# A two-layer graph network on one core: PE's sums into nodes go by turns to the lower and the upper 64 PSUM partitions, and the running sums are kept as two halves

## The chip, the core and the metric

The kernel runs on 1 core of one Trainium2 chip. The metric is the device time in microseconds (us) of one execution, the median of the runs shown. Its engines are TensorE (PE; the weight loads are listed as PEld), VectorE (DVE), ScalarE (ACT), GpSimd (POOL) and SyncE (SP), which only issues DMAs here. Each engine works its own queue in order and waits on semaphores for the others.

## The reference, cut to what matters

There are 12500 nodes with 64 features and 400000 edges sorted by destination `dst`. Both layers send a message along each edge and sum the messages of each destination node:

```python
h = maximum(layernorm(x), 0)
deg = segment_sum(1, dst);  norm = where(deg > 0, rsqrt(deg), 0)
agg = segment_sum((h * norm)[src] * edge_weight, dst)        # layer 0
x = x + (agg * norm) @ W0.T + b0
h = maximum(layernorm(x), 0)
aggr = segment_sum(relu(h[src] + edge_attr @ We + be), dst)  # layer 1
x = x + relu((h + aggr) @ W1 + b1) @ W2 + b2
```

All inputs and outputs are float32.

## The kernel before, in words

**Tiling.** The edges are cut into 125 rounds of 25 tiles of 128 edges; a round has five sections of five tiles. Because the edges are sorted, the destinations of one section lie in a window of 32 nodes that starts at a base which DVE reads from a table. The running sums `agg` lie in SBUF with the 64 features on partitions 0 to 63 and the nodes along the row (`agg[0:D, node]`).

**Gathers.** A row of the node table in DRAM is fetched for each edge. Most tiles are fetched by POOL, one indirect DMA per tile of 128 rows (`gather`, L548). POOL may start the gathers of section s of round i+1 once ACT has staged their indices (`stage_section`), which ACT does after PE has summed section s of round i (first layer) or after ACT's own work on it (second layer).

**The sums.** PE sums a section by five products (`window_sums`, L1384): the gathered rows [128 edges x 64] are the stationary operand, a one-hot matrix [128 edges x 32 nodes] that DVE made moves, and the five products accumulate in 64 partitions of one PSUM bank. DVE adds the result to `agg` (`add_window`, L1015). One float32 product shows in the trace as two records, so five products show as x10.

**The first layer** has two kinds of rounds at once. Rounds 0 to 62 are gathered by POOL as said. For rounds 63 to 124 no gather is made: DVE, ACT and PE sort the edges of a round by source cell (L1421, L1412, L1431) and PE picks rows out of a table held in SBUF (`find_rows`, L1435: 14 products in each of seven groups, whose outputs alternate between the two halves of the partitions of a bank). ACT weighs them (`weigh_rows`), and `sum_rows` (L1446) sums seven tiles per group into a window of 112 nodes, `round_p`, in 64 partitions; DVE adds it to `agg` once a round (`add_round`). The two kinds are woven into one loop of 62 rounds by an order written out by hand (`first_layer` on each engine); the beats 0 to 6 of a round are the seven groups. SP loads the row lists (`spread_rows`) and, when the last list of the last round is issued, sends for the kept features `x_back` (L466).

**The turn between the layers.** PE multiplies `agg` with the centred W0 in 20 groups of five products (L1540 to L1544, semaphore `mid_mm`; group n waits for DVE's work on group n-4), DVE adds them to `xres` (L1297) and normalizes; after every second group a tenth of the nodes, a chunk, goes through ACT's square, DVE's variance and `finish` (semaphore `own_ready`). POOL adds the edge bias to each ready chunk of the second layer's table (L557 to L562), SP stores it (`store_table(1)`), and when all ten chunks have landed POOL begins the second layer's gathers (L564). Meanwhile PE turns the new features (L1551) and ACT writes them into `agg[0:64]` (L750), so that the second layer's sums start from h. DVE, once the tenth chunk is ready, adds two things to the whole of `xres` (L975 and L976).

**The second layer** runs 125 rounds: PE transposes and multiplies the edge attributes (L1373, L1374, L1378, L1380), DVE adds the gathered rows, ACT applies relu, and `window_sums` sums the section. One tile of 25 is not gathered by POOL but looked up by PE (`look_up`, L1403), except in the first round. At the end PE multiplies `agg` with W1 (`first_product`, L1557) and W2.

**The start.** DVE counts degrees, ACT and PE turn the edge lists, which lie in the memory of `agg`; when that is done POOL clears `agg[0:64]` (L544). PE waits at first for all small parameter loads (`ld_par`, L1329).

The functions that the change touches, and their callers:

## Time and profile before

| | |
|---|---|
| median of 3 runs | 6222.11 us (6221.94 to 6222.55) |
| the profiled execution | 6226.52 us, its span 6224.7 us |
| PE busy | 4810.6 us (77%), PEld 3556.8 us (57%) |
| DVE, ACT, POOL busy | 3378.4 us (54%), 1632.7 us (26%), 4598.5 us (74%) |
| mean granted PE clock | 0.846 of 2.4 GHz |
| start of the first gather of layer 0, of layer 1 | 162.07 us, 2422.05 us |

The span runs from the first to the last instruction; the busy shares are averages over it. Matmuls are pipelined and their records overlap, so PE's busy time is not PE at its peak. A name such as `L549 POOL DMA_INDIRECT g<-table,stage` reads: line 549, engine POOL, the operation, output from inputs. Many DVE operations go through one helper and all have line 801. A time in brackets behind a row of the timeline is the engine's idle time before it and what ended it; "issue" is time in which the engine waited for nothing that the profile shows, and a wait for a POOL gather to land falls under it too.

### The profile page before, as it was taken

What the parts mean: (1) busy time and instruction counts of PE and PEld (TensorE: products, weight loads), DVE (VectorE), ACT (ScalarE), POOL (GpSimd) and SP (SyncE); (2) the same over time, 40 slices, a digit from 0 to 9 for tenths busy, and PEclk for the clock granted to TensorE, in tenths of its full rate; (3) what the DMA queues carried; (4) which work ended last, traced back from release to release, by engine and by line L of the source; (5) the groups of instructions that cost most, each with busy time, mean ns of one, the idle gap of its engine ahead of it and who ended that gap; (6) DMA issues with size and microseconds to landing.
All of it is one profiled execution on the core that took longest, in us unless ns stands there. A gap on an engine that the chain in (4) does not pass through costs nothing.

```text
span 6224.7 us, 135435 instructions
## 1 busy us (share of the span) xinstructions
PE 4810.6 (77%) x43171; PEld 3556.8 (57%) x43171; DVE 3378.4 (54%) x6766; ACT 1632.7 (26%) x6927; POOL 4598.5 (74%) x4652
## 2 busy tenths in 40 slices
PE   1588888888888886877777777777777777777777
PEld 1577777777778775544444444444444444444444
DVE  8788888888888876333333333333333333333332
ACT  4244444444444443111111111111111111111111
POOL 4777777777777774777777777777777777777774
PEclk7799999999999996888887788778888878878787
DMA  1323232232333331111111111111111111111111
GB/s 71 99 68 73 70 73 69 72 72 70 73 69 73 70 74 58 41 40 40 40 40 40 40 40 40 41 40 39 40 40 40 40 40 40 40 40 40 40 41 45
DMA packets 315883, 330.07 MB, mean 53 GB/s; under 512 B 99337, under 2 KB 238121, under 8 KB 315088
## 3 DMA queue, kind: packets, MB, share of 16 engines
q0 software_dynamic: 146432, 150.24, 13.1%
q1 hardware_dynamic: 169406, 179.26, 10.0%
q8 instruction: 24, 0.39, 0.0%
q14 instruction: 21, 0.17, 0.0%
HBM read 315.50 MB, written 13.63 MB: 53 GB/s over the span
## 4 chain that ended last, share of the span: by engine, by line
POOL 38%; issue 21%; PE 18%; DVE 14%; DVEq 4%; DMA 3%; ACT 2%; POOLq 1%; ACTq 0%; SPq 0%
POOL g L549 38%; PE ps L1421 5%; PE ps L1452 4%; PE ps L1442 3%; DVE xres L801 3%; PE ps L1386 3%; DVE rel_b L801 2%; DMA g<-table,stage 2%; DVE oh L801 2%; PE ps L1403 2%; DVE ea L833 1%; DVEq L1111 1%; DVE rows L1092 1%; DVE msg L801 1%; DVE xres L1050 1%
## 5 line engine op out<-in xcount | busy, mean ns | idle before, releaser
L549 POOL DMA_INDIRECT g<-table,stage x4576 | 4513.9, 986 | 1401.7 <-issue 1387.1
L1403 PE MATMUL ps<-rows 125*128 125x384 bf16 x6200 | 1443.1, 398 | 0.0
L1386 PE MATMUL ps<-oh,msg 128*64 128x32 f32 x6250 | 539.0, 239 | 837.6 <-ACT msg L769 836.5
L1386 PEld LDWEIGHTS ps<-oh,msg 128*64 128x64 f32 x6250 | 476.0, 156 | 993.4 <-issue 877.2
L769 ACT ACTIVATE msg<-msg 128x320 f32<-128x320 f32 x625 | 293.4, 469 | 2830.2 <-DVE msg L801 2830.2
L1403 PEld LDWEIGHTS ps<-rows 125*128 125x128 bf16 x6200 | 672.4, 115 | 587.3 <-issue 332.9
L801 DVE TENSOR_TENSOR msg<-ps,g 128x320 f32<-128x320 f32 x625 | 306.9, 491 | 1069.9 <-DMA g<-table,stage 1043.4
L801 DVE TENSOR_TENSOR agg<-agg,ps 64x32 f32 (+1 forms) x1002 | 185.5, 185 | 1141.4 <-PE ps L1386 905.0
L698 ACT ACTIVATE ea<-ps,rows 128x64 f32<-128x64 f32 x3038 | 661.4, 333 | 473.2 <-PE ps L1442 470.1
L1452 PE MATMUL ps<-rel_b,ea 128*64 128x112 f32 x6076 | 715.3, 273 | 90.3 <-ACT ea L698 88.7
L1452 PEld LDWEIGHTS ps<-rel_b,ea 128*64 128x64 f32 x6076 | 640.2, 147 | 101.4 <-ACT ea L698 96.3
L1442 PE MATMUL ps<-rows 128*64 128x64 f32 x12152 | 495.5, 236 | 118.8 <-DVE rows L1092 118.4
L801 DVE TENSOR_TENSOR oh<-ps,relw 128x160 f32<-128x160 f32 x940 | 303.3, 323 | 454.7 <-issue 442.3
L1378 PE MATMUL ps<-we_s,ea 128*128 128x256 f32 x1250 | 529.4, 511 | 0.5 <-ACT ea L758 0.5
L1442 PEld LDWEIGHTS ps<-rows 128*64 128x64 f32 x12152 | 441.2, 147 | 138.9 <-DVE rows L1092 129.8
L801 DVE TENSOR_TENSOR rows<-ps,group_id 125x896 bf16<-125x896 f32 x496 | 486.1, 980 | 0.0
L1421 PE MATMUL ps<-xres 128*98 128x128 f32 x3100 | 406.4, 281 | 28.3 <-DVE xres L801 19.7
L801 DVE TENSOR_TENSOR rel_b<-ps,rows 128x784 f32<-128x784 f32 x434 | 419.7, 967 | 3.8 <-PE ps L1452 3.8
L1421 PEld LDWEIGHTS ps<-xres 128*98 128x98 f32 x3100 | 356.6, 168 | 69.0 <-issue 48.3
L646 ACT CAST stage<-idx 128x5 int32 (+1 forms) x940 | 182.4, 195 | 762.9 <-PE ps L1386 761.4
L1380 PEld LDWEIGHTS ps<-we_s,ea 32*128 32x128 f32 x1250 | 221.6, 221 | 264.6 <-issue 264.6
L1386 PE MATMUL ps<-oh,g 128*64 128x32 f32 x3150 | 241.5, 226 | 127.4 <-issue 125.2
(167 smaller groups left out, 4571.1 us busy)
## 6 DMA issues: line engine op xcount, KB each, us to landing
rows<-cell_rows SPq DMA_DIRECT2D x434, 224.0 KB
g<-table,stage POOLq DMA_INDIRECT x4576
ea<-in_edge_attr_dram SPq DMA_DIRECT2D x625, 80.0 KB, 1.9
table<-rows SPq DMA_DIRECT2D x20, 312.5 KB
xres<-in_x_dram SPq DMA_DIRECT2D x1, 3125.0 KB
x_kept<-xres SPq DMA_DIRECT2D x1, 3125.0 KB
xres<-x_kept SPq DMA_DIRECT2D x1, 3125.0 KB
out_dram<-xres SPq DMA_DIRECT2D x10, 312.5 KB
```

The lines of the kernel that those rows point to most:

```text
L549: nc.gpsimd.indirect_dma_start(out=g[:, s, j, :], out_offset=None, in_=table_dram[L][:, :], in_offset=bass.IndirectOffsetOnAxis(ap=stage[: ...
L646: nc.scalar.copy(stage[:, s:s + 1, :], idx[:, one(i), s * TILES:(s + 1) * TILES]).then_inc(idx_staged, 1)
L698: last = nc.scalar.mul(found[:, g % 2, n, :], found_p(g)[:, n, :], slot_w[:, m:m + 1])
L769: nc.scalar.activation(msg[:, s, :, :], msg[:, s, :, :], ACT.Relu).then_inc(relued, 1)
L801: return nc.vector.tensor_tensor(o, a, b, op)
L1378: nc.tensor.matmul(mbank(s)[:, 0:(TILES - 1) * D], eaT[:, s % 2, 0, :], we_s[:, :, :].rearrange("p j d -> p (j d)"), start=True, stop=True)
L1380: last = nc.tensor.matmul(mbank(s)[:, (TILES - 1) * D:], eaT[0:ED, s % 2, 1, :], we_s[0:ED, 0, :], start=True, stop=True)
L1386: last = nc.tensor.matmul(to, rows_of[:, s, j, :], oh[:, s, j, :], start=(j == 0), stop=(j == TILES - 1))
L1403: last = nc.tensor.matmul(rows_p[h], hot[:, c, :], planes[:, 0:PARTS, k:k + Q4 // 2, :], start=(c == 0), stop=(c == NG - 1))
L1421: last = nc.tensor.matmul(cells_p, cell_f[:, s % RING, j, :], vals[:, s % RING, j, :, :].rearrange("p v q -> p (v q)"), start=(s == 0 and ...
L1442: last = nc.tensor.matmul(found_p(g)[h * POS:(h + 1) * POS, n, :], lo_oh[:, g % 3, n, h, :], tab[:, h * HALF + g * GT + n, :], start=True, ...
L1452: last = nc.tensor.matmul(round_p, found[:, g % 2, n, :], slot_oh[:, g % 2, n, :], start=(g == 0 and n == 0), stop=(g == NGRP - 1 and n == ...
```

## The change

1. `window_sums` and `sum_rows` send their products by turns to partitions 0 to 63 and 64 to 127 of the same PSUM columns: tile 0 to the lower half, tile 1 to the upper, and so on. Each half is an accumulation of its own.
2. `agg` is used on all 128 partitions: DVE's adds (`add_window`, `add_round`) take 128 rows in place of 64, in as many instructions, and POOL's first memset clears 128 rows.
3. What a node received is the sum of its two halves. The next product makes it: W0 and W1 are held twice, one copy per half of the partitions, and PE's products with `agg` contract over 128 rows in place of 64. For this `w0` and `w1` are loaded twice (two DMAs more on SP's queue ahead of the others, counted in `LOADS`), and the turn of `w0` is a product with 128 output rows.
4. Between the layers the upper half must be cleared again, since the second layer starts from h in the lower half. POOL does it ahead of the second layer's table: it waits until PE's 20 groups have all read `agg` (`mid_mm`), clears `agg[64:128]`, and waits for that before the first chunk. DVE waits for it (`half_zeroed`) after the tenth chunk, ahead of the two additions to `xres`.

The core of the diff:

```diff
-            nc.gpsimd.memset(agg[0:D, :], 0.0).then_inc(agg_zeroed, 1)
+            nc.gpsimd.memset(agg[:, :], 0.0).then_inc(agg_zeroed, 1)
...
             for L in range(2):
                 if L == 1:
 
+                    pool.wait_ge(mid_mm, NMG)
+                    nc.gpsimd.memset(agg[D:, :], 0.0).then_inc(half_zeroed, 1)
+                    pool.wait_ge(half_zeroed, 1)
                     pool.wait_ge(ld_par, 16 * LOADS)
                     for c in range(CH):
...
                     dve.wait_ge(own_ready, CH)
+                    dve.wait_ge(half_zeroed, 1)
...
-            nc.tensor.transpose(ps[0:D, 7, 0:D], w0_s[:, :], ident[0:D, 0:D]).then_inc(w0_tr, 1)
+            nc.tensor.matmul(ps[:, 7, 0:D], w0_s[:, :, :].rearrange("p h d -> p (h d)"), ident[0:D, 0:D], start=True, stop=True).then_inc(w0_tr, 1)
...
                 for j in range(TILES):
-                    last = nc.tensor.matmul(to, rows_of[:, s, j, :], oh[:, s, j, :], start=(j == 0), stop=(j == TILES - 1))
+                    h = j % 2
+                    last = nc.tensor.matmul(to[h * D:(h + 1) * D, :], rows_of[:, s, j, :], oh[:, s, j, :], start=(j < 2),
+                                            stop=(j >= TILES - 2))
...
                 for n in range(GT):
-                    last = nc.tensor.matmul(round_p, found[:, g % 2, n, :], slot_oh[:, g % 2, n, :],
-                                            start=(g == 0 and n == 0), stop=(g == NGRP - 1 and n == GT - 1))
+                    h = n % 2
+                    last = nc.tensor.matmul(round_p[h * D:(h + 1) * D, :], found[:, g % 2, n, :], slot_oh[:, g % 2, n, :],
+                                            start=(g == 0 and n < 2), stop=(g == NGRP - 1 and n >= GT - 2))
...
-                aggc = agg[0:D, 0:N].rearrange("f (p c) -> f c p", c=NC)
+                aggc = agg[:, 0:N].rearrange("f (p c) -> f c p", c=NC)
```

## Rows read from the trace of the kernel before

**Rows 1.** The page: granted clock by slice of the span; the chain by engine.

```profile
PEclk7799999999999996888887788778888878878787
...
POOL 38%; issue 21%; PE 18%; DVE 14%; DVEq 4%; DMA 3%; ACT 2%; POOLq 1%; ACTq 0%; SPq 0%
```

**Rows 2.** Groups, POOL's gathers, both layers: count, busy, mean ns, idle before.

```profile
L549 POOL DMA_INDIRECT g<-table,stage x1575 | 1678.5, 1066 | 480.9 <-issue 479.8 <-ACT stage L646 1.2
...
L549 POOL DMA_INDIRECT g<-table,stage x2997 | 2831.6, 945 | 919.6 <-issue 906.1 <-ACT stage L646 7.0 <-DMA table<-rows 6.4
```

**Rows 3.** Waits of PE in fifteen first-layer rounds: us in total, times, longest.

```profile
PE ps L1386 <- issue: 53.4, 17, 3.6
```

**Rows 4.** Timeline, one first-layer round: start, length, engine, line, operation, shapes, count.

```profile
1015.38 1.04 PE L1442 MATMUL ps<-rows 128*64 128x64 f32 x28
...
1016.24 1.51 PE L1452 MATMUL ps<-rel_b,ea 128*64 128x112 f32 x14
...
1025.71 0.77 PE L1386 MATMUL ps<-oh,g 128*64 128x32 f32 x10
```

**Rows 5.** Timeline, end of the first layer's rounds.

```profile
2319.60 1.17 POOL L549 DMA_INDIRECT g<-table,stage  x1 [0.30 <-issue]
...
2322.85 1.25 PE L1386 MATMUL ps<-oh,g 128*64 128x32 f32 x10 [3.14 <-issue]
...
2323.91 2.67 PE L1452 MATMUL ps<-rel_b,ea 128*64 128x112 f32 x13
...
2330.14 0.28 SPq L466 DMA_DIRECT2D xres<-x_kept  x1
...
2358.24 0.50 DVE L801 TENSOR_TENSOR msg<-ps,norm 125x325 f32<-125x325 f32 x1 [13.73 <-DMA xres<-x_kept]
```

**Rows 6.** Timeline, turn between the layers: PE and DVE, ACT, DVE again.

```profile
2358.79 36.97 PE L1542 MATMUL ps<-w0T,agg 64*125 64x65 f32 x160 [3.88 <-DVE msg L801]
...
2361.80 0.17 DVE L801 TENSOR_TENSOR mean<-mean,msg 125x5 f32<-125x5 f32 x1
...
2367.67 1.28 DVE L801 TENSOR_TENSOR mean<-mean,msg 125x5 f32<-125x5 f32 x1
...
2370.40 0.74 ACT L636 ACTIVATE rows<-xres 125x640 f32<-125x640 f32 x1 [3.90 <-DVE xres L801]
2375.36 0.74 ACT L636 ACTIVATE rows<-xres 125x640 f32<-125x640 f32 x1 [3.82 <-DVE xres L801]
...
2407.38 6.82 DVE L801 TENSOR_TENSOR xres<-xres,mean 125x6400 f32<-125x6400 f32 x1
2414.24 8.06 DVE L801 TENSOR_TENSOR xres<-xres,rows 125x6400 f32<-125x6400 f32 x1
```

**Rows 7.** Timeline, POOL alone: the memset near the start, and the turn.

```profile
93.74 10.76 POOL L544 MEMSET agg<- 64x12800 f32 x1 [2.32 <-ACT relw L621]
...
2402.15 1.53 POOL L560 TENSOR_TENSOR rows<-rows 125x640 f32<-125x640 f32 x1 [3.42 <-DVE rows L924]
2407.43 8.19 POOL L560 TENSOR_TENSOR rows<-rows 125x640 f32<-125x640 f32 x1 [1.46 <-DVE rows L924]
2422.05 1.08 POOL L549 DMA_INDIRECT g<-table,stage  x1 [6.43 <-DMA table<-rows]
```

**Rows 8.** Timeline, storing the first layer's table: the SP queue, and POOL after it.

```profile
133.66 15.07 SPq L440 DMA_DIRECT2D table<-rows  x10
...
161.18 0.16 POOL L566 MEMSET rows<- 128x64 f32 x1 [56.68 <-DMA table<-rows]
```

**Rows 9.** Timeline, start of the kernel: ACT's first copies out of PSUM.

```profile
75.53 6.01 ACT L621 COPY relw<-ps 128x500 f32<-128x500 f32 x7
```

**Rows 10.** Windows, L1542 alone: stretch, us, busy PE, PEld, granted clock, DMA share, GB/s.

```profile
2378.00:2382.00 4.00, 4.00 (x19) 4.00 (x19) 0.50 0.19 52
```

**Rows 11.** Timeline of PE in the second layer's loop: two sections' sums.

```profile
6116.21 1.25 PE L1386 MATMUL ps<-oh,msg 128*64 128x32 f32 x10 [3.38 <-ACT msg L769]
...
6124.17 0.77 PE L1386 MATMUL ps<-oh,msg 128*64 128x32 f32 x10
```

More of the change, by code:

```diff
@@ L49, in gnn_preln_two_layers @@
     MG = 5
-    LOADS = 2 + 3 + 2 + 2 + TILES - 1
+    LOADS = 4 + 3 + 2 + 2 + TILES - 1
     GROUP4 = 4
@@ L217, in gnn_preln_two_layers @@
         rstd = sb("rstd", [NP, NC])
-        w0_s = sb("w0_s", [D, D])
-        w0T = sb("w0T", [D, D + 1])
-        w1_s = sb("w1_s", [D, D])
+        w0_s = sb("w0_s", [D, 2, D])
+        w0T = sb("w0T", [2 * D, D + 1])
+        w1_s = sb("w1_s", [2 * D, D])
         w2_s = sb("w2_s", [2 * D, 2, D])
@@ L235, in win @@
         def win(s):
-            return ps[0:D, 7, s * WINDOW:(s + 1) * WINDOW]
+            return ps[:, 7, s * WINDOW:(s + 1) * WINDOW]
         iota_w = ps[:, 5, 0:DW]
@@ L241, in gnn_preln_two_layers @@
         turned = ps[:, 4, 0:2 * P].rearrange("p (v c) -> p v c", v=2)
-        round_p = ps[0:D, 3, 0:DW]
+        round_p = ps[:, 3, 0:DW]
         def first_win(s):
-            return ps[0:D, (7, 0)[s % 2], s * WINDOW:(s + 1) * WINDOW]
+            return ps[:, (7, 0)[s % 2], s * WINDOW:(s + 1) * WINDOW]
         def found_p(g):
@@ L395, in _ @@
             sp.dma_start(wgt_e, edge_rows(edge_weight)).then_inc(ld_wgt, 16)
-            sp.dma_start(w0_s[:, :], w0).then_inc(ld_par, 16)
-            sp.dma_start(w1_s[:, :], w1).then_inc(ld_par, 16)
+            for h in range(2):
+                sp.dma_start(w0_s[:, h, :], w0).then_inc(ld_par, 16)
+                sp.dma_start(w1_s[h * D:(h + 1) * D, :], w1).then_inc(ld_par, 16)
             for n, b in enumerate((b0, b2, be)):
```

8 lines of the change are left out of this document (4 added, 4 removed).

## The prediction

> **What bounds the kernel now.** I read first who is never idle, then who waits, then the turn between the layers. The chain of waits gives POOL 38%, issue 21% and PE only 18% of the span [rows 1]. The groups of POOL decide it. In the first layer 1575 gathers take 1678.5 us, and the idle time before them, 480.9 us, is the fixed 0.3 us of issue between two of them, with 1.2 us of waiting for ACT in all; together that is 2159.4 us, and the stretch from the first gather (162.07) to the end of the last (2320.77) is 2158.7 us [rows 2, 5]. So POOL never stands for PE or DVE in the first layer; a round lasts 25 x 1.371 = 34.3 us because POOL needs that for 25 gathers. The second layer is the same: 2997 gathers at 945 ns, with 919.6 us between them, 1.25 us each; 24 gathers make a round of 30.0 us. PE shows the other side: before its sums of the first layer it stands 53.4 us in fifteen rounds, 3.6 us a round, on a gather that has not landed [rows 3]. PE has slack where the change speeds it up. What is not covered by gathers are the start (162 us), the turn from the last gather of layer 0 (2320.77) to the first of layer 1 (2422.05), 101.3 us, and the end after the last gather.
>
> **The products by turns.** Steps of a stream at full clock: the seven-tile sum takes 1.51 us for 14 records, the five-tile sum 0.77 us for 10, both into one half; the row look-up, whose outputs already alternate between the halves, takes 1.04 us for 28 records, 37 ns each against 108 and 77 ns [rows 4]. If alternation lets the halves run beside each other, 14 records cost 8 (four products below, three above), 10 cost 6: 0.65 and 0.31 us less. At most that is 7 x 0.65 + 5 x 0.31 = 6.1 us a round, 378 us of PE time over 62 rounds, and 625 x 0.31 = 194 us in layer 1; at least it is nothing. All of it lies beside POOL's gathers, so in both loops I count it as 0; PE will only stand longer before its sums. DVE's adds keep their number and their row lengths and take 128 partitions instead of 64: 0. A gather is let go by ACT a round ahead, and POOL's waits for ACT (1.2 and 7.0 us [rows 2]) are all that earlier sums could give back, bound 8 us, taken as 0 since nearly all of it is the usual 0.3 us gap under another name.
>
> **The end of layer 0.** Here PE is on the path. The last gather ends at 2320.77, PE's last section (1.25 us) and the group behind it (2.67 us for 13 of 14 records) run at the low clock, DVE adds, marks rows, and SP sends for the kept features at 2330.14; they come at 2358.24, and DVE's work of the turn waits for them [rows 5]. By the same shares (6 of 10 and 8 of 14) PE saves 0.5 + 1.1 = 1.6 us. What PE does after 2330 stays hidden under the 28 us load.
>
> **The turn: the added wait.** Before, POOL added the bias to a chunk as soon as it was ready, 1.53 us each; nine of ten chunks were done and mostly stored when the last became ready, so that only the tenth was exposed: 2407.43 + 8.19 = 2415.62, and 6.43 us later the first gather [rows 7]. (It took 8.19 us because it stood behind DVE's addition of 6.82 us; DVE's second one took 8.06 us because it stood behind POOL [rows 6, 7].) Now POOL first waits for the 20 groups of PE. These end at 2358.79 + 36.97 = 2395.76, without a gap, at 4.62 us per chunk [rows 6]. Queued behind that wait on POOL are the memset, all ten chunks, their stores on SP and every gather of layer 1. Step by step, on the clock of before:
> - PE's groups end 2395.8. The memset is of 64 partitions x 12800, as the one at 93.74: 10.76 us [rows 7]; done 2406.6.
> - DVE, no longer held up by POOL's additions (1.28 against 0.17 us for the same add [rows 6]), has its tenth chunk ready by about 2400 and then waits for the same memset. So POOL's ten additions (15.4 us) and DVE's two (13.6 us) start together at 2406.7, and the rows show that they exclude each other. If they alternate as before, both of DVE's get in early: POOL ends at 2406.7 + 29.0 = 2435.7.
> - Chunks leave POOL every 1.54 us, but in layer 0 ten stores issued from 133.66 on had landed only at 161.18, 27.5 us, 2.75 each [rows 8]. With DVE's two additions ahead, the second chunk is ready about 2423.4; nine stores at 2.75 end at 2448.1. If the store kept up, the end would be 2435.7 + 6.4 = 2442.1. The burst of layer 0 is the nearer row; I take 2447.5.
> The first gather moves from 2422.05 to 2447.5: +25.5 us. PE's turns and ACT's copies into the lower half go on meanwhile and are hidden; the memset of the upper half needs nothing of theirs.
>
> One rule of the Trainium skill bears on this place (SBUF — State Buffer, section Who interferes with whom): a DVE instruction with two SBUF inputs contends with a GpSimd instruction that reads SBUF, and not with one that only writes. By it DVE's adds pass beside the memset, as in the steps above. If instead the memset shuts DVE out like POOL's additions do [rows 6], DVE's last two chunks (about 4 us) come after 2406.7, POOL starts with the chunks that are ready, and the same occupation gives 2406.7 + 29 + 2.5 = 2438.2, with the stores 2444.6 to 2446. The sum hardly depends on it.
>
> **The other edits.** The first memset clears 128 partitions instead of 64. By the row it takes 10.76 us again; were it twice that, POOL stands 56.68 us idle before its next work [rows 7, 8]. Two small DMAs more ahead of `ld_par`: ACT fetches PE's first results only at 75.53, when its own work ends [rows 9]; should PE come later than that, POOL's 56.68 us lie behind it too. The products with W0 and W1 contract over 128 rows with as many columns moved and loaded: 0, unless the clock answers (below). In layer 1's last section, low clock like the 1.25 us of [rows 11], 0.5 us less.
>
> **Sum.** +25.5 - 1.6 - 0.5 = +23.4 us. The profiled span of 6224.7 would become 6248.1, its execution 6226.5 about 6249.9; against the median 6222.1 that is 6245.5, I say 6245. The profiled execution lies 4.4 us above the median.
>
> **The rivals.**
> - *The clock helps the turn.* PE's 160 records there run at the low level (0.50 of full speed) although PE is busy all the time [rows 10], with 64 rows active. With 128 rows PE may be granted 2.4 GHz. Then DVE sets the pace: two ACT squares are 4.96 us apart, less 1.11 without POOL's collision, 3.85 per chunk; with the first chunks shorter still PE's groups end up to 10 us earlier, and first gathers come at about 2437.5: +15.5 - 2.1, 6235.5. For it: the page has PE at the high level in dense stretches. Against: nothing but the row count changes.
> - *POOL keeps the port.* If POOL's ten additions pass before DVE's, they end at 2422.1 and the stores, from 2408.3 on, at 2435.8: +13.7 - 2.1, 6233.7. Against: DVE's 8.06 us and POOL's 8.19 us took turns.
> - *PE sets the rounds after all* (not slower). If POOL's 0.3 us gaps hide waits that PE causes, the first layer gives back up to 378 us: 5844 + 25, about 5870. It decides from the point where POOL's gap shrinks below 0.3 us. Against: the gap is the same in both layers and at the very start, when all indices are staged.
> - *The clock hurts.* Less work makes PE cold more often: the second layer is at 0.8 already [rows 1]. A section in the cold took 7.96 us from sum to sum [rows 11] against the 6.0 us that POOL needs. If PE stayed cold throughout, minus the 0.5 us saved, layer 1 would grow by 625 x 1.4 = 900 us. Against: a cold PE falls behind, is busy without a gap, and warms (the section at 6124.17).
> - *The upper half costs nothing*: if PE's groups or the memset were ready while POOL waits for DVE anyway, 6221. Against: POOL's first chunk was at 2367.
>
> **Chances.** Forecast 0.62 (its own range 6238 to 6252); clock helps 0.14; POOL keeps the port 0.10; PE sets the rounds 0.03; clock hurts 0.03; costs nothing 0.04; the rest, 0.04, for rounds of layer 0 that shift by a tenth of a us against POOL. The range, 6231 to 6253, takes in the first three cases. About 0.2%, 12.4 us, is what can be told from no change; its border, 6234.6, runs through the second and third case: faster 0.04, same 0.18, slower 0.78.
>
> **What would show it.** Right: mean gather 1066 and 945 ns and POOL's gap 0.3 us in both layers as before; PE's records of L1386 and L1452 denser, its wait before the sums longer than 3.6 us a round; a POOL memset of 10.8 us from about 2394; ten additions of POOL behind it, two of them 7 to 8 us longer; the first gather of layer 1 about 127 us after the last of layer 0, against 101.3. Wrong: a shorter round of layer 0, a product stream of the turn at the high clock, POOL's additions in one run of 15 us, or rounds of layer 1 above 30.0 us.

## The result and the profile after

The kernel after takes 6240.81 us (median of 8 runs, 6239.22 to 6243.06), the kernel before on the same chip 6222.66 us (median of 8 runs): ratio 1.0029, 95% interval [1.0018, 1.0040]. It is slower by 18 us. The interval begins at 0.18%, just under the 0.2% (12.4 us) that the forecast took as the least that can be told from no change. The profiled executions lie closer together, 6226.52 and 6239.22 us, because that of before is 3.9 us above its median and that of after 1.6 us below: of the 18 us, 12.7 can be looked for in the two traces.

The two spans, cut at POOL's gathers as the forecast cut them:

| stretch | before | after | change | forecast |
|---|---|---|---|---|
| start to first gather | 162.1 us | 161.4 us | -0.6 | 0 |
| gathers of layer 0, first start to last end | 2158.7 | 2146.9 | **-11.8** | 0 |
| turn: to the first gather of layer 1 | 101.3 | 123.6 | **+22.3** | +23.9 |
| gathers of layer 1 | 3749.7 | 3755.1 | +5.4 | 0 |
| after the last gather | 52.9 | 50.2 | -2.7 | -0.5 |
| span | 6224.7 | 6237.3 | +12.6 | +23.4 |

The groups of POOL's gathers in the two layers, from the kernel after (columns as in [rows 2]):

```profile
L550 POOL DMA_INDIRECT g<-table,stage x1575 | 1667.1, 1058 | 480.5 <-issue 468.6 <-ACT stage L650 11.9
...
L550 POOL DMA_INDIRECT g<-table,stage x3001 | 2840.8, 947 | 923.6 <-issue 901.8 <-ACT stage L650 12.5 <-DMA table<-rows 9.2
```

Against [rows 2], a gather of layer 0 lasts 8 ns less, and that alone is the gain of the layer: 1678.5 - 1667.1 = 11.4 us. The idle time before them is the same to 0.4 us. The name ACT stage stands on gaps of 0.3 us here, and is no new wait. The time that moved is inside the gathers.

PE in the kernel after, first the rounds of layer 0 and their end with the queue's request for the kept features, then the last section of layer 1 (start, length):

```profile
1006.50 1.03 PE L1449 MATMUL ps<-rows 128*64 128x64 f32 x28
1007.36 0.93 PE L1460 MATMUL ps<-rel_b,ea 128*64 128x112 f32 x14
...
2304.57 0.51 PE L1392 MATMUL ps<-oh,g 128*64 128x32 f32 x10 [1.14 <-issue]
...
2316.22 0.28 SPq L467 DMA_DIRECT2D xres<-x_kept  x1
...
2344.35 0.50 DVE L805 TENSOR_TENSOR msg<-ps,norm 125x325 f32<-125x325 f32 x1 [17.12 <-DMA xres<-x_kept]
...
6131.11 0.82 PE L1392 MATMUL ps<-oh,msg 128*64 128x32 f32 x10 [3.43 <-ACT msg L773]
```

The turns do what they say. The fourteen records of a node sum (seven products) take 0.93 us where [rows 4] had 1.51, the ten of a window sum (five products) 0.51 where they had 0.77, the look-up its 1.03; a cold window sum 0.82 where [rows 11] had 1.25. PE's busy time falls from 4810.6 to 4407.9 us. Before its window sums PE now stands longer (view of waits, the stretch of [rows 3], where it was 53.4 us):

```profile
PE ps L1392 <- issue: 84.4, 20, 5.4
PE ps L1460 <- DVE rel_b L805: 27.7, 15, 1.9
PE ps L1392 <- DVE oh L805: 22.0, 11, 2.1
```

The turn between the layers in the kernel after (PE's last sixteen groups are 160 records, that is 80 products, without a gap from 2344.90 on, 36.98 us; the first four ran before it):

```profile
2381.95 10.76 POOL L558 MEMSET agg<- 64x12800 f32 x1 [73.62 <-PE ps L1550]
...
2382.45 0.17 DVE L805 TENSOR_TENSOR mean<-mean,msg 125x5 f32<-125x5 f32 x1
2382.53 0.48 DVE L805 TENSOR_TENSOR xres<-xres,msg 125x320 f32<-125x320 f32 x1
...
2383.78 8.95 DVE L828 TENSOR_SCALAR rstd<-rstd 125x10 f32<-125x10 f32 x1
...
2392.79 29.92 POOL L564 TENSOR_TENSOR rows<-rows 125x640 f32<-125x640 f32 x10
...
2399.02 1.62 DVE L928 SCALAR_TENSOR_TENSOR rows<-xres,rstd 125x640 f32<-125x640 f32 x1
...
2400.67 8.04 DVE L805 TENSOR_TENSOR xres<-xres,mean 125x6400 f32<-125x6400 f32 x1
...
2408.74 8.05 DVE L805 TENSOR_TENSOR xres<-xres,rows 125x6400 f32<-125x6400 f32 x1
...
2431.95 0.97 POOL L550 DMA_INDIRECT g<-table,stage  x1 [9.24 <-DMA table<-rows]
```

POOL stands 73.62 us for the last PE group, clears, and only then adds the bias to all ten chunks. Before, six of the ten additions had been done when PE's last group ended. DVE was working on the eighth chunk when the memset began, and its tenth is ready at 2400.64 (the row at 2399.02), 7.9 us behind POOL's first addition; only then do its two long additions start. By that time POOL has done four additions and is in the fifth. The sixth and the seventh take 8.13 us each, the others 1.5 to 2.1; together the ten take 29.92 us.

### The profile page after: what moved, and what is told of

It is laid out like the page before. It is cut to its first block, busy times and chain, and to the rows that moved or that the text cites. A ratio compares the mean times of both kernels' runs of the same rounds, so it can differ in the third digit from the quotient of the medians.

```text
span 6237.3 us, 135441 instructions
## 1 busy us (share of the span) xinstructions
PE 4407.9 (71%) x43172; PEld 3139.2 (50%) x43172; DVE 3389.7 (54%) x6766; ACT 1632.8 (26%) x6927; POOL 4611.3 (74%) x4653
## 4 chain that ended last, share of the span: by engine, by line
POOL 36%; issue 25%; PE 15%; DVE 15%; DMA 4%; DVEq 3%; ACT 1%; POOLq 0%; SPq 0%; ACTq 0%
POOL g L550 36%; DVE xres L805 5%; PE ps L1428 4%; PE ps L1449 3%; DMA g<-table,stage 3%; PE ps L1460 2%; DVE rel_b L805 2%; PE ps L1392 2%; PE ps L1410 2%; DVE oh L805 2%; DVE ea L837 1%; DVE rows L1097 1%; DVEq L1116 1%; DVE msg L805 1%; DVEq L805 1%
## 5 line engine op out<-in xcount | busy, mean ns | idle before, releaser
L1392 PE MATMUL ps<-oh,msg 128*64 128x32 f32 x6250 | 372.8, 243 | 996.0 <-ACT msg L773 995.9
L1392 PEld LDWEIGHTS ps<-oh,msg 128*64 128x64 f32 x6250 | 310.5, 157 | 1147.8 <-issue 1041.1
L805 DVE TENSOR_TENSOR agg<-agg,ps 128x32 f32 (+1 forms) x1002 | 194.1, 194 | 824.4 <-PE ps L1392 542.0
L1460 PE MATMUL ps<-rel_b,ea 128*64 128x112 f32 x6076 | 496.4, 287 | 114.1 <-DVE rel_b L805 112.3
L1449 PE MATMUL ps<-rows 128*64 128x64 f32 x12152 | 533.9, 244 | 4.9 <-DVE rows L1097 4.9
L1392 PE MATMUL ps<-oh,g 128*64 128x32 f32 x3150 | 200.8, 244 | 416.8 <-issue 336.1
L1449 PEld LDWEIGHTS ps<-rows 128*64 128x64 f32 x12152 | 478.8, 153 | 16.2 <-DVE rows L1097 5.7
L1428 PE MATMUL ps<-xres 128*98 128x128 f32 x3100 | 434.3, 293 | 68.3 <-DVE xres L805 57.2
L1460 PEld LDWEIGHTS ps<-rel_b,ea 128*64 128x64 f32 x6076 | 410.0, 154 | 124.1 <-issue 116.5
L1392 PEld LDWEIGHTS ps<-oh,g 128*64 128x64 f32 x3150 | 170.3, 159 | 457.9 <-issue 352.9
```

Of the source, the lines that this page charges most:

```text
L805: return nc.vector.tensor_tensor(o, a, b, op)
L1392: last = nc.tensor.matmul(to[h * D:(h + 1) * D, :], rows_of[:, s, j, :], oh[:, s, j, :], start=(j < 2), stop=(j >= TILES - 2))
L1428: last = nc.tensor.matmul(cells_p, cell_f[:, s % RING, j, :], vals[:, s % RING, j, :, :].rearrange("p v q -> p (v q)"), start=(s == 0 and ...
L1449: last = nc.tensor.matmul(found_p(g)[h * POS:(h + 1) * POS, n, :], lo_oh[:, g % 3, n, h, :], tab[:, h * HALF + g * GT + n, :], start=True, ...
L1460: last = nc.tensor.matmul(round_p[h * D:(h + 1) * D, :], found[:, g % 2, n, :], slot_oh[:, g % 2, n, :], start=(g == 0 and n < 2), stop=(g ...
```

## Experiments

The twelve kernels ran in three groups of four, each on one chip beside the kernel before, whose medians there were 6223.2, 6223.9 and 6224.9 us. The table has each kernel's median, its difference from the kernel before of its own group, and the stretches of its profiled execution, which can lie up to 4 us from the median. What a line stands for is told below it. A difference under about 12 us is small against what can be told: the intervals of memset_last, [0.9987, 1.0005], and layer0_adds_later, [0.9983, 1.0001], include 1, and those of pieces, layer0_nodes and rank_after end within 0.1% of it.

| kernel | median, us | against before | layer 0 | turn | layer 1 | end |
|---|---|---|---|---|---|---|
| before | | | 2158.7 | 101.3 | 3749.7 | 52.9 |
| after | 6240.8 | +18.2 | 2146.9 | 123.6 | 3755.1 | 50.2 |
| memset_only | 6251.1 | +27.9 | 2160.1 | 126.0 | 3750.5 | 53.6 |
| layer0_only | 6210.5 | -12.7 | 2143.3 | 100.0 | 3750.2 | 54.0 |
| layer1_only | 6253.2 | +30.0 | 2157.9 | 123.7 | 3752.5 | 51.7 |
| pieces | 6217.6 | -5.7 | 2146.2 | 96.9 | 3760.0 | 50.9 |
| layer0_windows | 6212.5 | -11.4 | 2143.7 | 101.0 | 3750.4 | 53.3 |
| layer0_nodes | 6216.4 | -7.5 | 2150.1 | 100.3 | 3750.2 | 52.8 |
| rank_after | 6234.0 | +10.1 | 2154.2 | 111.7 | 3749.1 | 55.7 |
| memset_last | 6220.6 | -3.3 | 2146.2 | 104.5 | 3755.1 | 50.8 |
| windows_twice | 6302.9 | +77.9 | 2221.4 | 113.0 | 3750.2 | 50.9 |
| layer0_rank_after | 6212.5 | -12.5 | 2144.5 | 99.8 | 3749.6 | 55.5 |
| layer0_adds_later | 6220.3 | -4.6 | 2145.3 | 93.3 | 3763.0 | 50.9 |
| adds_later | 6245.9 | +20.9 | 2145.1 | 116.6 | 3769.6 | 50.4 |

### Where the loss is made: the memset alone

```diff
 # the kernel before, POOL, layer 1
+                    pool.wait_ge(mid_mm, NMG)
+                    nc.gpsimd.memset(agg[D:, :], 0.0).then_inc(half_zeroed, 1)
+                    pool.wait_ge(half_zeroed, 1)
                     pool.wait_ge(ld_par, 16 * LOADS)
 # DVE, layer 1
                     dve.wait_ge(own_ready, CH)
+                    dve.wait_ge(half_zeroed, 1)
```

> The kernel before, with nothing of the change but the memset of agg's partitions 64 to 127 between the layers, POOL's wait for the last PE group ahead of it and the waits of POOL and DVE for it; nothing reads what it clears. My theory: the whole loss is made here, so the turn from layer 0's last gather to layer 1's first takes 101.3 + 22 to 24 = 123 to 125 us, and the median lies 21 to 25 us above the kernel before (6244 to 6248). Rival, that the products with 128 rows or the sums by turns lengthen the turn: the turn is well under 120 us and the median under 6238.

+27.9 us, ratio 1.0042 [1.0028, 1.0055], above the 21 to 25 expected (the profiled execution is the slowest of five); the turn is 126.0 us, 24.7 more than before. So the wait and the memset, with nothing else of the change, cost more than the whole change does, and the rest of the change gives back about 10 us. POOL in that turn:

```profile
2395.64 10.76 POOL L557 MEMSET agg<- 64x12800 f32 x1 [73.32 <-PE ps L1546]
2406.49 29.90 POOL L563 TENSOR_TENSOR rows<-rows 125x640 f32<-125x640 f32 x10
2448.32 0.96 POOL L549 DMA_INDIRECT g<-table,stage  x1 [11.94 <-DMA table<-rows]
```

The same three steps as in the kernel after, with the stores' tail 11.94 us long instead of 9.24. The forecast's steps ended at 2435.7 for the additions and 2447.5 for the gather; here they are 2436.4 and 2448.3, though in another order: here too DVE's tenth chunk comes 7.9 us behind POOL's first addition, and not ahead of the memset's end. Why the tail is 2.7 us shorter in the kernel after (and 9.26 in layer1_only) no run tells.

### Where the gain is made: the turns by layer

```diff
 # layer0_only: the kernel after, without the memset and its waits; in layer 1 h = 0 for every product,
 # the addition in agg[0:D], and the product with w1_s[0:D, :], aggc[0:D]
             def window_sums(rows_of, s, to, turns):
                 for j in range(TILES):
-                    h = j % 2
+                    h = j % 2 if turns == 0 else 0
```

> The kernel after, with the turns between the partition halves in layer 0 alone: layer 1 sums into the lower half as before, and the memset and its waits are gone. My theory: layer 0's gathers really end about 12 us sooner because PE is done sooner, the turn takes 101.3 - 1.5 = about 100 us again, and layer 1 its old 3749.7: 6222.7 - 11.8 - 1.5 = 6209 (6207 to 6213), so it beats both kernels. Rival, that the 11.8 us of layer 0 are scatter between executions (the 8 runs of the kernel after lie 4 us apart): layer 0's gathers take about 2158 us again and the median is 6220 to 6222.

6210.5 us, ratio 0.9979 [0.9970, 0.9988]: faster than both kernels. Layer 0 keeps its gain (2143.3) and the turn is 1.3 us shorter than in the kernel before.

```diff
 # layer1_only: the kernel after, with layer 0's window sums (turns == 1 only) and its node sums in the lower half
-                    h = j % 2
+                    h = j % 2 if turns == 1 else 0
...
-                    last = nc.tensor.matmul(round_p[h * D:(h + 1) * D, :], found[:, g % 2, n, :], slot_oh[:, g % 2, n, :],
+                    last = nc.tensor.matmul(round_p[0:D, :], found[:, g % 2, n, :], slot_oh[:, g % 2, n, :],
```

> The kernel after, with both kinds of sums of layer 0 in the lower half again; the product with the doubled weight, the memset and the turns in layer 1 stay. My theory: layer 0's gathers take 2158 to 2159 us again and are the only place where the change gained, so the median is 6240.8 + 12 = 6250 to 6254; layer 1's gathers take 3755 as in the kernel after if its own turns cost the 5 us. Rival, layer 0's gain comes from elsewhere (the product's setup, the memset's width): the median stays within 3 us of 6240.8.

The mirror image, with layer 0's sums in the lower half and the rest as in the kernel after: 6253.2 us, ratio 1.0047 [1.0033, 1.0061], layer 0 at 2157.9 again and the turn at 123.7. The gain in layer 0 is real and comes from its turns. Layer 1 took 3752.5, less than the 3755 expected but above the 3749.1 to 3750.5 of all eight kernels that sum layer 1 in one half and leave DVE's long additions where they were.

Then one kind of sum at a time in layer 0, everything else as in layer0_only:

```diff
 # layer0_windows: layer0_only with the node sums back
-                    last = nc.tensor.matmul(round_p[h * D:(h + 1) * D, :], found[:, g % 2, n, :], slot_oh[:, g % 2, n, :],
+                    last = nc.tensor.matmul(round_p[0:D, :], found[:, g % 2, n, :], slot_oh[:, g % 2, n, :],
 # layer0_nodes: layer0_only with the window sums back (turns is 0 or 1, never 5)
-                    h = j % 2 if turns == 0 else 0
+                    h = j % 2 if turns == 5 else 0
```

> Layer 0 by turns in the window sums alone (5 products of 64 columns per section); its node sums (the products of 49 that add a round) and all of layer 1 in the lower half, no memset. Theory so far: the gain in layer 0 is not PE's own time but the moment at which DVE's operations with two inputs from SBUF meet a gather's start (in the kernel before one of 25 gathers in nearly every round took 1.53 us beside DVE's 625-element operation, 62 gathers of 1.5 us or more; with both kinds of turns 17). The node sums save most of PE's time and release DVE's beats, so this kernel keeps some 50 to 62 such gathers and gains 0 to 5 us: 6217 to 6222. Rival, that the window sums release the additions that DVE waits for: 6209 to 6213.

> Layer 0 by turns in the node sums alone, window sums and layer 1 in the lower half, no memset. Theory so far: this has nearly all of the gain of layer 0 by turns (gathers of 1.5 us or more fall from 62 to under 25, layer 0's gathers take 2143 to 2150 us in all): 6209 to 6215. Rival: 6217 to 6222.

My expectation was the wrong way round. The window sums, which save PE the lesser part, bring nearly the whole gain (2143.7; 6212.5 us), the node sums 8.6 us of it (2150.1; 6216.4 us). The two don't add up: what one of them saves is mostly all that there is. The gathers of 1.5 us or more, which I took for the cause, number 32 with the window sums alone and 63 with the node sums alone, as many as in the kernel before, and 17 with both (those of 2 us and more left out).

The lengths of the rounds tell where the gain sits (25 gathers each, from the start of one round's first gather to the next's). The first three rounds take 32.7 + 34.8 + 37.8 = 105.3 us before and 32.2 + 32.8 + 32.9 = 97.9 us in layer0_only. From the eleventh round on they take 34.2 in the kernel before, most within 0.1; in layer0_only they move between 33.8 and 34.7, 34.1 in the mean; with the window sums alone 33.8 and 34.45 take turns. So 7.4 of 15.4 us come from three rounds, about 0.1 us from each of the others. From the eleventh round on all three kernels with turns are alike, 34.13 us in the mean against 34.23 before, whichever sum takes them; what sets layer0_nodes apart is its first ten rounds, 343.3 us against 336.3 in layer0_only, 336.7 with the window sums alone and 345.0 before. Why the start gains so much with the window sums, no run tells.

### Is PE hidden in layer 0?

This asks the forecast's first step directly: PE is given work instead of being relieved of it.

```diff
 # the kernel before
-            def window_sums(rows_of, s, to):
-                for j in range(TILES):
+            def window_sums(rows_of, s, to, times=1):
+                for j in [j for _ in range(times) for j in range(TILES)]:
                     last = nc.tensor.matmul(to, rows_of[:, s, j, :], oh[:, s, j, :], start=(j == 0), stop=(j == TILES - 1))
...
 # layer 0
-                        window_sums(g, s, first_win(s))
+                        window_sums(g, s, first_win(s), 2)
```

> The kernel before with each of layer 0's 315 window sums done twice on PE (the second set of five products starts the sum anew), so PE has about 0.39 us more per section and 1.9 us more per round, and nothing else changes. By the forecast's step, that POOL alone sets layer 0's rounds and PE's time is hidden to within 6 us a round: 6221 to 6226 and rounds of 34.2 us. By the rival that the runs so far point to, that DVE's order of work with its waits for PE's sums takes as long as POOL's 25 gathers (34.2 to 34.3 us a round; a gather's collisions are where the two meet) and PE's sums lie in it: 0.4 to 1.9 us more in each of 63 rounds, 6245 to 6340.

+77.9 us, ratio 1.0128 [1.0112, 1.0143]. A window sum takes 1.29 us instead of 0.74, so PE gets about 5 x 0.55 = 2.7 us more per round, and the rounds take 35.3 us, in part 36.4, instead of 34.2: layer 0's gathers need 62.7 us more, and DVE is then 12 us further behind (21.3 us from the last gather to the request for the kept features, 9.4 before). At 34.2 us per round PE's work was not hidden: of 2.7 us more, about 1.1 show, so at most some 1.6 us a round lay in slack. POOL now waits for staged indices. The gaps before its gathers, 480.9 us before, add up to 566.3, and 166 of them, longer than the usual 0.3 us in the mean, bear ACT's name:

```profile
  issue: 429.8, 1409
  ACT stage L646: 136.5, 166
```

The trace of the kernel before hinted at it, in a view that the forecast read only as a sum over the span. The chain of waits by line, first of the stretch from 400 to 2200 us, then from 3000 to 5000 us, both of the kernel before:

```profile
by line: issue 20.0%; PE ps L1421 14.6%; PE ps L1452 10.2%; PE ps L1442 10.2%; DVE xres L801 8.0%; DVE rel_b L801 6.0%; PE ps L1386 5.1%; DVE oh L801 4.4%; DVEq L1111 4.0%; DVE rows L1092 3.5%; DVE xres L1050 2.2%; DVEq L801 1.9%; DVEq L110
...
by line: POOL g L549 63.3%; issue 24.0%; DMA g<-table,stage 3.1%; PE ps L1403 2.7%; PE ps L1386 1.2%; DVE msg L801 0.9%; PE ps L1378 0.8%; ACT msg L769 0.5%; DVE quad L993 0.5%; PE ps L1380 0.4%; POOLq L569 0.4%; DVE g L1000 0.3%; POOLq L57
```

In layer 0 the chain does not pass over POOL among its first lines at all; 14.6 + 10.2 + 10.2 + 5.1 = 40% of it is PE, 20% issue, the rest mostly DVE. POOL's 38% of [rows 1] are layer 1. In the kernel after the same stretch of layer 0 reads:

```profile
by line: issue 27.7%; DVE xres L805 14.3%; PE ps L1428 11.5%; PE ps L1449 10.1%; PE ps L1460 7.1%; DVE rel_b L805 6.0%; DVE oh L805 4.7%; DVE rows L1097 3.5%; PE ps L1392 3.4%; DVEq L1116 3.1%; DVEq L805 1.8%; DVEq L1107 1.5%; DVEq L315 0.7
```

Less of it is PE (32%) and more is issue, as PE stands before its window sums. A caution belongs to this view: a wait for a gather to land is called issue, so the chain can hang on POOL without naming it. In the kernel before, PE's third window sum of a round does so at first and no longer at the end. Here are the section's last gather and the sum in round 6 and in round 59:

```profile
355.37 0.94 POOL L549 DMA_INDIRECT g<-table,stage  x1 [0.30 <-issue]
...
357.92 0.74 PE L1386 MATMUL ps<-oh,g 128*64 128x32 f32 x10 [3.57 <-issue]
...
2168.48 1.12 POOL L549 DMA_INDIRECT g<-table,stage  x1 [0.30 <-issue]
...
2171.22 0.74 PE L1386 MATMUL ps<-oh,g 128*64 128x32 f32 x10
```

PE starts 1.6 us after the gather's end in both, but has stood 3.57 us for it in the first and not at all in the second. (The view of [rows 3] has 3.6 us a round because it lies in the early rounds; from the eleventh on the mean is 1.7.)

How can POOL never wait and still not be what sets the round? Both loops took 34.2 us. The gathers' lengths show the two sliding past each other: one gather per round lasts 2.15 us, as it starts inside the same DVE operation, and it was the 14th of its 25 in the fourth round of the kernel before, the 17th in the 62nd. POOL came three gathers, 3.7 us, further ahead of DVE in 58 rounds, so DVE's loop with PE in it was the longer one, by 0.06 us a round, and POOL had room to run ahead. PE's sums show the same drift: the first of a round starts 6.13 us after its section's last gather in round 6 and 8.62 us in round 59. In layer0_only the long gather goes from the 15th in the fourth round to the 13th in the eighth and stays there or one beside it, and that distance is 3.75 us in round 21 and 3.74 in round 59; in layer0_nodes it is 4.31 and 4.29 in rounds 6 and 59. Now DVE and PE are the faster ones and wait for gathers, PE before two of its five window sums. From there PE's savings are worth nothing, and that point was 0.1 us away. The forecast's bound of 378 us and its nothing were both wrong for the same reason.

### What the gathers lose beside DVE

Timeline of POOL and DVE in one round of the kernel before, and the first of these DVE operations in a round of layer0_only:

```profile
1205.54 0.80 DVE L801 TENSOR_TENSOR xres<-rows 128x625 bf16 x1
1205.63 1.53 POOL L549 DMA_INDIRECT g<-table,stage  x1 [0.30 <-issue]
...
1210.05 1.42 DVE L801 TENSOR_TENSOR xres<-xres 128x2450 bf16<-128x2450 bf16 x1
1210.14 2.15 POOL L549 DMA_INDIRECT g<-table,stage  x1 [0.30 <-issue]
...
1220.09 0.68 DVE L1092 TENSOR_SCALAR rows<-rows,lo_col 128x896 f32<-128x896 bf16 x1
1220.21 1.37 POOL L549 DMA_INDIRECT g<-table,stage  x1 [0.30 <-issue]
```

```profile
1225.50 0.80 DVE L802 TENSOR_TENSOR xres<-rows 128x625 bf16 x1
...
1226.14 0.97 POOL L550 DMA_INDIRECT g<-table,stage  x1 [0.30 <-issue]
```

A gather that starts inside an operation with two inputs in SBUF is longer by nearly what that operation still has to run: by 0.59 us of 0.71, by 1.21 of 1.33. Where it starts near the operation's end, next to nothing is lost (0.97 us). A one-input operation does it too, the TENSOR_SCALAR at 1220.09: the gather is 0.43 us longer, of 0.56. The 0.94 us of a free gather times 1575 is 1480 us; the rest of POOL's busy time in these gathers is what collisions add, 1678.5 - 1480.5 = 198 us in the kernel before and 1663.5 - 1480.5 = 183 us in layer0_only. In the kernel before some 42 of the 198 us lie beside that TENSOR_SCALAR and 144 beside four operations with two inputs. The 15 us between the two kernels are all but 0.4 us of layer 0's gain: PE's shorter sums do not act on a wait of POOL but move where the gathers meet DVE. To see whether fewer collisions make the layer shorter without PE, DVE's order was changed in the kernel before:

```diff
                     make_window(i, 2)
+                    finish_window(i, 2)
                     if sorts:
                         rank_in_partition(i)
-                    finish_window(i, 2)
```

> The kernel before, with nothing of the change; in DVE's order of a round of layer 0 the three operations that rank the cells (625 elements, the first with both inputs from SBUF, 0.80 us, the one that met the gather of 1.53 us) come behind the weighing of window 2 instead of ahead of it, so about 0.23 us later. Theory of collisions: the gather that took 1.53 starts before the operation and takes 0.94 to 1.2, and the kernel before becomes faster without a faster PE: 6200 to 6218 (0.1 to 0.35 us in each of 59 rounds). Rival, that the gain of layer 0 needs PE's shorter sums: 6221 to 6225.

The collisions did fall, by 42 us (to 156). Yet the gathers' stretch fell by 4.5 us only, since POOL then ran ahead until the indices were missing: the gaps before its gathers grew by 37 us, from 480.9 to 518.1. The turn grew by 10.4 us, because DVE, further behind POOL, came late to its end (19.7 us from the last gather to the request for the kept features, 9.4 before): +10.1 us in all. Neither theory had that. It agrees with windows_twice: the collisions are time that POOL had, and the loop of DVE and PE sets the rounds (34.3 to 34.6 us, once in twelve 35.5).

The same edit in layer0_only:

> Layer 0 by turns (the kernel with layer 1 and the memset as before) and DVE's ranking behind the weighing of window 2. Alone the new order took 42 us off the gathers' own time in layer 0 but made the rounds 34.3 to 34.5 us, POOL waiting 81 us for the staged indices. If that longer chain holds PE's sums, the turns shorten it: rounds of 33.5 to 34.0 us and a median of 6180 to 6205, under all kernels so far. Rival, the order's chain is DVE's own and holds no PE time: rounds stay at 34.3 or more, median 6216 to 6235.

With the shorter sums the new order costs nothing in the turn, and the rounds take 34.1 us, as without it: 6212.5 us. Neither number was met. The 2.15 us gather is back in 59 rounds, 184 us of collisions in all. That fits a DVE that again waits for the gathers and meets them at a fixed point: the first sum of a round starts 6.26 us after its gather in round 21 and in round 59. That the two loops have this length in common only through the collisions is argued from the patterns, not shown.

### The turn: what each piece costs

```diff
 # memset_last: the kernel after, POOL, layer 1: the memset and its wait moved behind the loop over the ten chunks;
 # DVE waits for half_zeroed behind its two long additions and not ahead of them
+                    pool.wait_ge(mid_mm, NMG)
+                    pool.wait_ge(chunk_ready, 2 * CH)
+                    nc.gpsimd.memset(agg[D:, :], 0.0).then_inc(half_zeroed, 1)
```

> The kernel after, with the whole memset behind POOL's ten additions instead of ahead of them, where POOL waits 6.4 us for the last store in the kernel before. Theory: the ten additions go as before (4.97 us apart, the last 8.2 us beside DVE's 6400-element addition), the memset takes 10.8 and only its 4.4 us past the store's wait cost: turn 103 to 105 us, median 6220 to 6223. DVE's second 6400-element addition, with two inputs from SBUF, keeps its 6.8 to 8.1 us beside the memset, since only reads exclude each other. Rival, that a memset on POOL and DVE's additions exclude each other: the memset or the addition takes 14 us or more, and the turn 108 to 113 us.

Turn 104.5, median 6220.6, as the theory said; against the kernel before the ratio is 0.9996, no difference. DVE and POOL:

```profile
2393.48 6.82 DVE L805 TENSOR_TENSOR xres<-xres,mean 125x6400 f32<-125x6400 f32 x1
2393.53 8.19 POOL L561 TENSOR_TENSOR rows<-rows 125x640 f32<-125x640 f32 x1 [1.46 <-DVE rows L928]
2400.34 8.06 DVE L805 TENSOR_TENSOR xres<-xres,rows 125x6400 f32<-125x6400 f32 x1
2401.84 10.76 POOL L566 MEMSET agg<- 64x12800 f32 x1
```

The memset of 10.76 us lies over DVE's second addition, and neither is longer than before. The 8.06 us are 1.4 us behind POOL's addition, which ends at 2401.72, and 6.7 of its own.

```diff
 # pieces: the kernel after, POOL, the loop over the chunks; DVE waits for half_zeroed, CH
+                        pool.wait_ge(mid_mm, (c + 1) * CHC // MG)
...
+                        nc.gpsimd.memset(agg[D:, 0:N].rearrange("f (p c) -> f c p", c=NC)[:, cs, :], 0.0).then_inc(half_zeroed, 1)
+                        pool.wait_ge(half_zeroed, c + 1)
                         pool.wait_ge(own_ready, c + 1)
```

> The kernel after with the memset cut into ten, one of 10 columns of every 100 ahead of each of POOL's ten additions; each waits for the two PE groups that have read its columns, and POOL waits for its own instruction before. My theory: each piece takes 1.1 to 1.3 us and lies in the 3.4 us in which POOL waits for the next chunk, so the turn is 100 to 103 us, and the median is 6240.8 - 22 = 6217 to 6221. Rival, each piece shuts DVE's reciprocal or its one-input operation on rstd out as the whole memset did for 8.9 us, and stretches the cycle of 4.97 us by about 1 us ten times: the turn is 110 to 113 us and the median 6227 to 6231.

The turn is 96.9 us, shorter than in the kernel before, and the median 6217.6 us. A piece takes 2.33 us (the columns lie 100 apart), not 1.1, and still lies inside POOL's wait; the chunks come 5.09 us apart instead of 4.97. The additional gain comes from DVE's long additions: they wait for the last piece, so POOL's tenth addition takes 1.54 us and not 8.2. Part of it is given back in layer 1, where the second gather starts inside such an addition:

```profile
2404.93 6.82 DVE L807 TENSOR_TENSOR xres<-xres,rows 125x6400 f32<-125x6400 f32 x1
2406.03 6.53 POOL L550 DMA_INDIRECT g<-table,stage  x1 [0.30 <-issue]
```

The last pair moves only DVE's two long additions, behind its wait for the stored table, in the kernel after (adds_later) and in layer0_only (layer0_adds_later).

```diff
                     dve.wait_ge(own_ready, CH)
-                    link(mul(xres[:, :, :], xres[:, :, :], mean[:, :].unsqueeze(2).to_broadcast([NP, NC, D]), ALU.add))
-                    link(mul(xres[:, :, :], xres[:, :, :], rows[:, 1, :].unsqueeze(1).to_broadcast([NP, NC, D]), ALU.add))
...
                 dve.wait_ge(chunk_stored, 16 * CH * (L + 1))
+                if L == 1:
+                    link(mul(xres[:, :, :], xres[:, :, :], mean[:, :].unsqueeze(2).to_broadcast([NP, NC, D]), ALU.add))
+                    link(mul(xres[:, :, :], xres[:, :, :], rows[:, 1, :].unsqueeze(1).to_broadcast([NP, NC, D]), ALU.add))
```

> The kernel after with DVE's two 6400-element additions to xres behind its wait for the stored table. Forecast's step, that POOL's additions and DVE's exclude each other: POOL's ten additions behind the memset take 15 to 17 us instead of 29.9. What that gains at the first gather tells what sets it: if the ten stores (2.75 us apart by the forecast's rows) do, the first gather starts 34 to 36 us after the first addition instead of 39.2, and the gathers that then meet DVE's additions give 5 to 8 us back: 6238 to 6244. Rival, that POOL's additions set it: the first gather 23 to 26 us after the first addition, 6226 to 6234.

> Layer 0 by turns, and DVE's two 6400-element additions to xres behind its wait for the stored table instead of ahead of it. POOL's last addition then takes 1.5 us instead of 8.2, so the first gather starts 6.5 us sooner (turn 93 to 94 us), but the two additions of 6.8 and 8.1 us then meet the first gathers and one or two of these take 7 us. Theory, that the collision is only moved: gain of 0 to 4 us, median 6206 to 6211. Rival, a gather meets one addition at most for a fraction of it: 6203 to 6205.

POOL and the stores in adds_later:

```profile
2391.56 16.76 POOL L564 TENSOR_TENSOR rows<-rows 125x640 f32<-125x640 f32 x10
...
2423.82 6.98 POOL L550 DMA_INDIRECT g<-table,stage  x1 [15.50 <-DMA table<-rows]
...
2431.11 6.53 POOL L550 DMA_INDIRECT g<-table,stage  x1 [0.30 <-issue]
```

The ten additions take 16.76 us where they took 29.92: DVE's long additions were the other 13 us. The first gather starts 32.3 us after the first addition, a little sooner than the 34 to 36 expected; the additions end at 2408.3, so the ten stores have become the bound, 30.7 us for ten from the first issue at 2393.12 on, 3.1 us each. (SP issues layer 1's first attribute loads right behind the tenth store, at 2409.76; how much of the 30.7 us is theirs no run tells.) Two gathers then give 12 us back, more than I had said, and the kernel gains nothing: 6245.9 us, 20.9 above its kernel before where the kernel after is 18.2 above its own, and outside the 6238 to 6244 expected. In layer0_adds_later the same: turn 93.3 as expected, but layer 1 loses 12.8 us, and 6220.3 us is above both ranges expected. My two expectations of what is given back (5 to 8, and 2.5 to 6.5 us) were both too low.

### Layer 1

In the kernels that sum layer 1 by turns its gathers take 3 to 5 us more (pieces and adds_later aside, which have the collisions just told). Past 2600 us 31 gathers last over 1.0 us in the kernel after, one in layer0_only, none in the kernel before. One of the 31:

```profile
3247.85 0.43 DVE L805 TENSOR_TENSOR quad<-quad,place 128x256 f32<-128x256 f32 x1
3247.91 1.18 POOL L550 DMA_INDIRECT g<-table,stage  x1 [0.30 <-issue]
```

It is the same loss. All 31 gathers start inside this operation with two inputs in SBUF, and what they take beyond 0.94 us adds up to 5.4 us, as much as the stretch is longer. That the sum, done sooner, is what moves the operation onto them is inferred; layer1_only has 21 such gathers and memset_last 31.

## Why the prediction was right, and where it was not

The direction came out as forecast, slower, at 6240.8 us against 6245, inside 6231 to 6253. The mechanism that outweighs the rest is the forecast's, and memset_only shows it alone. Four of its steps missed: both loops, the order of the work behind the memset, and the end.

- **Both loops at nothing: missed.** Layer 0's gathers got 11.8 us shorter. "POOL never stands for PE or DVE in the first layer" was read rightly; "a round lasts 34.3 us because POOL needs that for 25 gathers" did not follow. 25 x (0.94 + 0.30) = 31.0 us of it are gathers and gaps, 3.2 us are collisions with DVE, and DVE and PE needed as long for their own round. What the runs showed in its place: a loop of DVE and PE 0.06 us longer than POOL's, less slack for PE than its waits suggest (2.7 us more on PE is about 1.1 us more per round), and a gain that ends after 0.1 us a round. The rival with up to 378 us had the direction and not the stop. Only the remainder of 0.04 named the shift "by a tenth of a us".
- **The sign that would show it** was wrong for the same reason: the mean gather went from 1066 to 1058 ns.
- **The end of layer 0**, -1.6: measured 7.9 us from the last gather to the request instead of 9.4, -1.5. The agreement proves little: memset_only, whose sums are those of the kernel before, has 7.6 us, and layer1_only 8.1.
- **The turn**, +25.5 - 1.6 = +23.9: measured +22.3. PE's groups 36.98 us (36.97), the memset 10.76 (10.76), the ten additions 29.92 (29.0), two of them at 8.13 us. The term that was mis-sized is the stores' tail, 11.8 us in the sum and 9.24 in the trace; in memset_only it is 11.94. The rule of the additions, that they exclude each other, is shown by adds_later (16.76 us), and so is that the stores come next.
- **DVE's tenth chunk "ready by about 2400" and both engines' additions "together at 2406.7": missed.** On the clock of before (13.9 us more than in the kernel after, by the arrival of the kept features) the tenth chunk was ready at 2414.5, mostly because the memset held DVE up for 8.95 us, and DVE's long additions started 7.9 us behind POOL's first. This is the alternative that the forecast worked out and set aside. It gave the first gather at 2444.6 to 2446; measured is 2445.8, against the 2447.5 of the sum.
- **The rival that POOL keeps the port** did not come: DVE got both its additions in. **That the clock helps** did not either: 160 records (80 products) over 128 rows took 36.98 us at the granted clock of 0.50 again. **That the clock hurts** neither: the span's mean went from 0.846 to 0.826, layer 0 (400 to 2200 us) from 0.95 to 0.89, but layer 1 (2500 to 6150 us) kept 0.81.
- **Layer 1 at nothing: missed by 5.4 us**, the end by 2.2 us in the other direction. There the last window sum saved 0.43 us and PE's second group of products with W1 began 4.76 us after the first instead of 5.68; the forecast counted only the sum. The rest is not shown to be the change's: over all kernels the end takes 50.2 to 55.7 us, 50.9 in windows_twice, which has no turns.
- **DVE beside the memset.** The two-input additions of 0.17 and 0.48 us at 2382.5 passed beside it, and so did the 6400-element one of memset_last. The one-input TENSOR_SCALAR at 2383.78 did not: 8.95 us, until 0.02 us after the memset's end, where it takes 0.17. The Trainium skill (SBUF — State Buffer, section Who interferes with whom) has both halves: a DVE instruction with two SBUF inputs contends only with a GpSimd instruction that reads, while tensor_scalar can enter a mode that takes the shared port pair, which the engine that comes first holds for its whole instruction. The trace agrees with both, with 0.17 and 0.48 us for the first and 8.95 for the second; in which mode the TENSOR_SCALAR ran it does not show. The forecast used the first half and treated DVE's work at this place as one. In the sum it moved little, 1.5 to 3 us by the forecast's own alternative, as POOL was busy for the same time anyway.
- **Against the median.** The sum of steps was +23.4 and the traces have +12.6; the forecast time is nevertheless only 4 us off, because the executions profiled lay 3.9 us above and 1.6 us below their medians. Part of that closeness is luck.

The kernel to keep is layer0_only, 6210.5 us, 0.21% faster than the kernel before [0.12% to 0.30%], just at the border of what can be told, and 30 us faster than the kernel after: the turns only where nothing has to be cleared for them. In the trace of that pair, 23.6 of 28.3 us are the turn.

## What to carry to other kernels

Read the chain of waits for each stage by itself before calling an engine the bound: its share of the whole span was one stage's here, and an engine that never waits can still have a second loop of the same length beside it. Ask what stands behind "issue" in that chain, as a wait for a gather does. Doubling a suspect's work tells in one run how much of it is hidden. A clearing or a wait added on an in-order engine costs what queues behind it, not what it takes itself; put it behind the queued work or in pieces into that engine's gaps.

## What the runs showed of the hardware

- Matmuls with 64 columns of weights that alternate between the two halves of PSUM's partitions overlap in fp32: five products of 128x32 (ten records) take 0.51 us instead of 0.77, seven of 128x112 (fourteen records) 0.93 instead of 1.51.
- A gather of 128 rows takes 0.94 us on POOL and 0.30 between two, and it grows where it starts inside a DVE operation on two SBUF inputs (up to 6.98 us inside one of 6.82 us) or inside the one-input TENSOR_SCALAR of 0.68 us (1.37 us). A DVE operation that starts after the gather leaves it at 0.94: the one at 1207.62 us in the kernel before, inside the gather from 1207.46 on.
- A memset on POOL of 64 partitions by 12800 takes 10.76 us, and one of 128 partitions as long. One of 64 x 1250 with a stride of 100 takes 2.33 us, 1.9 ns per element in a row instead of 0.84.
- In layer 0 (400 to 2200 us) PE was busy for 1502 us at a granted clock of 0.95 before and for 1291 us at 0.89 after. A record of the sort products, which the change does not touch, went from 280 to 292 ns in the mean over 20 rounds, and they were busy for 140.0 us instead of 130.5; the node sums, over the same rounds, for 161.8 instead of 230.0.
